# Spectra of the chosen weights: from four fp32 products to split products of rounded parts and rests, with the orders and loads redone

## The chip, the cores and the metric

One core of one Trainium2 chip (trn2) runs the whole program. The metric is the device time of one execution, in microseconds (us), as the median of three runs.

## The reference, cut to what matters

```python
def attention(Q, K, V):                  # B=8, L=256, D=1024 in 8 heads; K = V = ctx
    corr = ifft(fft(q) * conj(fft(k))).real          # along L, each of the 1024 channels alone
    w, idx = top_k(corr, 11)             # the 11 best shifts of each channel
    w = softmax(w)
    out = sum_i w_i * v[min(pos + idx_i, L - 1)]     # v shifted by each chosen shift
def ffn(x):                              # W 1024x1024, 16 experts of rank 16
    return x @ W.T + b + sum_e probs_e * (x @ A_e.T) @ B_e.T
x = x + tanh(g_xattn) * attention(layernorm(x), ctx, ctx)
x = x + tanh(g_ffn) * ffn(layernorm(x))
```

## The kernel before, in words

The work is cut into 16 units u (8 batches, 2 halves of 512 channels each), and, for the second half, into 16 row tiles j (128 rows of 1024). Fourier transforms are products with tables of cosines and sines on TensorE (PE). Folding the 256 positions around their middle makes every transform a product over 128 partitions.

A unit runs through all engines:

- `normalize_queries` (ScalarE, ACT), `fold_queries` (GpSimd, POOL) and `query_spectra` (PE, L264, 2 fp32 products into tq_ps).
- `fold_values` (POOL), `round_values` (ACT), `rest_of_values` (POOL), then `even_values` and `odd_values` on PE (L273 to L294). These are split products: table and data each stand as a rounded part (fp32r) and a rest, and part times part, rest times part and part times rest are added up in PSUM, 14 products a unit. ACT copies the results out (`copy_even_values`, `copy_odd_values`).
- `score_products`, `score_sums` (VectorE, DVE), `scores` (PE, L305), `copy_scores` (ACT), `unfold_scores`, `first_tops`, `last_tops` (DVE: the 11 best of 256 for 4 tiles), `top_softmax` and `all_exps` (ACT), `choose` (DVE, L920: keeps the chosen weights) and `fold_weights` (POOL, L1224).
- `turn_weights` (PE, L314, 8 transposes into xw_ps), `copy_weights` (ACT, L624, with the gate as scale, into wfold, which is planes 6 and 7 of WX), `even_weights` (PE, L319, L320) and `odd_weights` (PE, L324, L325): the spectra of the chosen weights, 4 fp32 products of 128x512 a unit, each of which the trace shows as 2 matmuls. `odd_weights` writes the banks that `even_products` (DVE, L929, L930) reads, so it waits for it.
- `even_products`, `constant_term` (ACT), `odd_products` (DVE, L937, L938), `product_sums` (POOL, L1230, L1231; DVE for units 0, 14, 15), `outputs` (PE, 8 matmuls in fp32) and `add_outputs` (DVE, L953 to L956), which adds to the rows in xr.

A row tile then takes `output_sums` and `output_squares` (ACT; `layer_stats` and `last_scales` on DVE for the last batch), `row_scales` (POOL), `normalize_rows` (ACT, L648), `turn_rows` (PE, L339), `round_rows` (ACT, L655), `rest_of_rows` (DVE, L978), `ffn_rounded` (PE, L352, 32 fp32r products), `ffn_rest` (L359, 16), `gated_bias` (POOL) and `add_ffn` (DVE, L985), and is stored.

`prepare_weights(n)`, 16 times, works the experts into W on PE (L253), DVE (L870), ACT (L507) and POOL (L1218), and fills gaps in the first 145 us; `ffn_rounded(0)` needs all 16.

Every engine executes its list in the order that is written out by hand, and semaphores do the waiting. In the middle of the run the lists are loops over k, so that a PE round is: even_weights(k), turn_rows, even_values(k+2), odd_weights(k), query_spectra(k+2), odd_values(k+2), ffn_rounded(k-3), scores(k+2), outputs(k), turn_weights(k+1), ffn_rest(k-3). On DVE a round is: first_tops(k), add_outputs(k-2), even_products(k-1), rest_of_rows(k-4), add_ffn(k-5), odd_products(k-1), last_tops(k), score_products(k+1), score_sums(k+1), choose(k), unfold_scores(k+1). All loads and stores are issued by SyncE's queue (SP), in order, each after its own wait: a queue entry that waits holds back what stands behind it.

The waits that matter later:

```python
def odd_weights(u, read, count):        # PE; read = p2e_done: even_products(u) has read xw_ps
    pe.wait_ge(read, count)
def row_sums(b):                        # ACT; the queries of batch b have landed
    act.wait_ge(ld_xq[b], 16)
def copy_weights(u):                    # ACT; turned, and WX free of unit u - 1
    act.wait_ge(tp_full, u + 1)
    if u > 0:
        act.wait_ge(o_full, u)
```

## Time and profile before

| what | us |
|---|---|
| three runs | 522.24, 521.5, 518.92 (median 521.5) |
| the profiled execution, its own time | 522.07 |
| its span, first to last instruction | 520.3 |
| mean granted TensorE clock | 0.968 of full |
| busy PE / DVE / POOL / ACT | 484.6 / 388.6 / 312.7 / 292.5 |

"Busy" counts the time in which at least one instruction of the engine was under way. A matmul's shown length holds its way through the array, so back-to-back matmuls overlap: what one costs is the distance between two starts. "Idle before" names what ended an engine's wait. The span leaves 1.8 us of the execution's own time outside.

### The profile page before, as it was taken

The numbers are of one execution on the slowest core, as the hardware profiler recorded it, in microseconds if no ns is written. First come the engines' busy times: TensorE is split into PE (matmuls) and PEld (weight loads), VectorE is DVE, ScalarE is ACT, GpSimd is POOL, SyncE is SP. The second block draws the span as 40 slices with busy tenths as digits, with TensorE's granted clock in tenths as the row PEclk, the third lists the DMA queues.
The fourth block names the chain that finished last, engine by engine and source line by source line (L and its number), as shares of the span: only waits on it lengthen the run. The fifth ranks groups of instructions, "written<-read, shape, count | busy, mean of one in ns | idle before, by whom it ended". The sixth has DMA issues, their size and how long they took to land.

```text
span 520.3 us, 5956 instructions
## 1 busy us (share of the span) xinstructions
PE 484.6 (93%) x1914; PEld 325.0 (62%) x1914; DVE 388.6 (75%) x705; ACT 292.5 (56%) x592; POOL 312.7 (60%) x244
## 2 busy tenths in 40 slices
PE   8796976979799999999999999999999999999696
PEld 3453443444476767676777777767767677667574
...
GB/s 255 407 414 66 0 81 122 0 1 203 122 0 1 162 122 81 0 159 125 82 1 140 144 82 1 150 79 135 1 81 1 81 10 32 42 27 14 42 40 41
DMA packets 11087, 46.13 MB, mean 89 GB/s; under 512 B 1712, under 2 KB 1712, under 8 KB 9136
## 3 DMA queue, kind: packets, MB, share of 16 engines
...
q14 instruction: 16, 0.13, 0.1%
...
## 4 chain that ended last, share of the span: by engine, by line
PE 73%; ACT 2%; POOL 2%; DVE 1%; DMA 1%; issue 1%; SPq 0%; POOLq 0%; DVEq 0%; ACTq 0%
PE fo_ps L352 24%; PE fo_ps L359 11%; PE vo_ps L331 4%; PE vo_ps L332 4%; PE tq_ps L264 4%; PE tq_ps L305 4%; PE tq_ps L339 3%; PE xw_ps L320 2%; PE xw_ps L319 2%; PE xw_ps L314 2%; PE xw_ps L324 2%; PE xw_ps L325 2%; DMA gbias<-in_b 1%; PE vo_ps L294 1%; PE vo_ps L293 1%
## 5 line engine op out<-in xcount | busy, mean ns | idle before, releaser
L352 PE MATMUL fo_ps<-w_hi,xT_r 128*128 128x512 f32 x256 | 83.4, 407 | 2.7 <-ACT xT_r L655 2.2
L352 PE MATMUL fo_ps<-w_lo_r,xT_r 128*128 128x512 f32 x256 | 81.6, 400 | 0.0
L1224 POOL TENSOR_TENSOR prob<-left 128x512 f32<-128x512 f32 x32 | 40.1, 1274 | 53.7 <-DVE left L920 53.7
L359 PE MATMUL fo_ps<-w_hi,xT_r 128*128 128x512 f32 x256 | 64.8, 405 | 0.0
L352 PEld LDWEIGHTS fo_ps<-w_hi,xT_r 128*128 128x128 f32 x256 | 48.7, 192 | 16.5 <-ACT xT_r L655 3.4
L352 PEld LDWEIGHTS fo_ps<-w_lo_r,xT_r 128*128 128x128 f32 x256 | 49.1, 192 | 12.1
L359 PEld LDWEIGHTS fo_ps<-w_hi,xT_r 128*128 128x128 f32 x256 | 47.3, 188 | 12.3 <-issue 1.9
L1207 POOL TENSOR_TENSOR KV_r<-KV,KV_r 128x1024 fp32r<-128x1024 f32 x15 | 35.8, 2388 | 30.6 <-ACT KV_r L572 30.6
L1230 POOL TENSOR_TENSOR WX<-WX 128x1024 f32<-128x1024 f32 x13 | 31.3, 2408 | 33.2 <-DVE WX L938 33.2
L624 ACT ACTIVATE WX<-xw_ps,pairs 128x1024 f32<-128x1024 f32 x16 | 17.8, 1113 | 42.3 <-PE xw_ps L314 42.3
L655 ACT ACTIVATE xT_r<-tq_ps 128x1024 fp32r<-128x1024 f32 x16 | 16.4, 1027 | 44.6 <-PE tq_ps L339 38.4
L331 PE MATMUL vo_ps<-WX,inv 128*128 128x512 f32 x64 | 33.9, 612 | 6.8 <-POOL WX L1231 4.1
L1213 POOL TENSOR_TENSOR xr<-xr,gbias 128x1024 f32<-128x1024 f32 x16 | 38.0, 2378 | 3.2 <-ACT xhat L648 3.2
L985 DVE TENSOR_TENSOR xr<-xr,fo_ps 128x1024 f32<-128x1024 f32 x16 | 19.4, 1213 | 24.8 <-PE fo_ps L359 24.8
L592 ACT ACTIVATE corr<-tq_ps 128x512 f32<-128x512 f32 x16 | 9.5, 595 | 48.5 <-PE tq_ps L305 48.5
L890 DVE TENSOR_TENSOR corr<-corr,tq_ps 128x512 f32<-128x512 f32 x16 | 11.0, 686 | 34.2 <-ACT corr L592 34.2
L929 DVE TENSOR_TENSOR WX<-xw_ps,V 128x1024 f32<-128x1024 f32 x16 | 19.6, 1224 | 20.3 <-PE xw_ps L320 10.4
L332 PE MATMUL vo_ps<-WX,inv 128*128 128x512 f32 x64 | 33.6, 607 | 0.0
L305 PEld LDWEIGHTS tq_ps<-inv,QX 128*128 128x128 f32 x256 | 30.8, 192 | 4.4 <-DVE QX L885 2.0
L305 PE MATMUL tq_ps<-inv,QX 128*128 128x128 f32 x256 | 31.4, 276 | 0.4 <-DVE QX L885 0.3
L1231 POOL TENSOR_TENSOR WX<-WX 128x1024 f32<-128x1024 f32 x13 | 31.8, 2443 | 0.0
L648 ACT ACTIVATE xhat<-xr,shift,rstd 128x1024 f32<-128x1024 f32 x16 | 19.7, 1234 | 18.5 <-POOL shift L1182 17.1
...
## 6 DMA issues: line engine op xcount, KB each, us to landing
...
```

The costliest lines, as they stand in the source:

```text
L264: mm(tq_ps[:, n, :], tab[:, c:c + P], src[:, :], start=True, stop=True).then_inc(q_full, 1)
L305: last = mm(tq_ps[:, n, cols], QX[:, plane, cols], inv[:, c:c + P], start=True, stop=True)
L331: mm(vo_ps[:, n, :], inv[:, c0:c0 + P], WX[:, p0, :], start=True, stop=False)
L332: last = mm(vo_ps[:, n, :], inv[:, c1:c1 + P], WX[:, p1, :], start=False, stop=True)
L352: mm(fo_ps[:, q, :], xT_hi[:, k, :], wt[:, k, q * HALF:(q + 1) * HALF], start=(k == 0 and wt is w_hi), stop=False)
L359: last = mm(fo_ps[:, q, :], xT_lo[:, k, :], w_hi[:, k, q * HALF:(q + 1) * HALF], start=False, stop=(k == KD - 1))
L648: nc.scalar.activation(xhat[:, :], x_tile(b, r), ACT.Identity, bias=shift[1][:, b, r:r + 1], scale=rstd[1][:, b, r:r + 1]).then_inc(xhat_d ...
L1207: ptt(KV_r[:, 0::2, :], KV[:, 0::2, :], KV_r[:, 1::2, :].bitcast(F32), ALU.subtract).then_inc(kv_lo, 1)
L1213: ptt(x_tile(j // 2, j % 2), x_tile(j // 2, j % 2), gbias[:, :], ALU.add).then_inc(gb_added, 1)
L1224: ptt(prob[:, :, f * P:(f + 1) * P], left[:, :, 0:P], left[:, :, P:L], op).then_inc(fold_step, 1)
L1230: ptt(WX[:, 0:4:2, :], WX[:, 0:4:2, :], WX[:, 1:4:2, :], ALU.add).then_inc(p2s_done, 1)
L1231: ptt(WX[:, 4:8:2, :], WX[:, 4:8:2, :], WX[:, 5:8:2, :], ALU.subtract).then_inc(p2s_done, 1)
```

## The change

In the words of the diff: `even_weights` and `odd_weights` become split products, as those of the values are already: 12 products in fp32r a unit instead of 4 in fp32. For that, the four tables are held as a rounded part and a rest (`round_weight_tables` on ACT, `rest_of_weight_tables` on DVE, once), `copy_weights` writes its output rounded, and a new DVE instruction a unit, `rest_of_turned`, takes the rest (the turned weights in PSUM times the gate, less the rounded part) into planes 2 and 3 of WX. `even_weights` waits for it (`wl_done`) and no longer for `copy_weights` alone. The table is loaded in three pieces. SP's order: the queries of batch 1 are loaded between W's rows 3 and 4, the values of batch 1 before the rows of batches 0 and 1, the queries of batches 3 and 4 one place earlier, store(6) before load_queries(7). ACT's two scrap buffers become one, with waits to match. The written-out orders of PE, ACT, DVE and POOL are redone at both ends; in the middle, PE keeps its round (from k = 8 with ffn_rounded before odd_values), and DVE's has rest_of_turned(k-1) behind first_tops(k), and score_products ahead of last_tops.

```diff
-QC, QS, WC, WS, OC, OS, IDENT = range(0, 7 * P, P)
+QC, QS = 0, P
+
+WC, WS, OC, OS, WTAB = range(0, 5 * P, P)
+IDENT = WTAB
...
-        tab = sb("tab", [P, IDENT + P])
+        tab = sb("tab", [P, 2 * P])
+        wtab_hi, wtab_lo = (sb(f"wtab_{n}", [P, WTAB], F32R) for n in ("hi", "lo"))
+        ident_sb = sb("ident_sb", [P, P])
...
-        scrap = [sb(f"scrap{n}", [P, D], BF16) for n in (1, 2)]
+        scrap = sb("scrap", [P, D], BF16)
...
-        WX = sb("WX", [P, 8, HALF])
-        wfold = WX[:, 6:8, :]
+        WX, WX_r = whole_and_split("WX", [P, 8, HALF])
+
+        wfold, wfold_lo = WX_r[:, 6:8, :], WX_r[:, 2:4, :]
         V = sb("V", [P, 2, 4, HALF])
...
+        wtab_room = xT_room[:, 0, 0:4, :].rearrange("p k n -> p (k n)")
...
-            sp.dma_start(tab[:, :], table).then_inc(ld_tab, 16)
+            sp.dma_start(tab[:, :], table[:, 0:2 * P]).then_inc(ld_tab, 16)
+            sp.dma_start(wtab_room, table[:, 2 * P:2 * P + WTAB]).then_inc(ld_wtab, 16)
+            sp.dma_start(ident_sb[:, :], table[:, 2 * P + WTAB:]).then_inc(ld_ident, 16)
...
-            for k in range(2, KD):
+            for k in range(2, 4):
                 sp.dma_start(W_sum[:, k, :], W[k * P:(k + 1) * P]).then_inc(ld_W[k], 16)
+            load_queries(1)
+            for k in range(4, KD):
+                sp.dma_start(W_sum[:, k, :], W[k * P:(k + 1) * P]).then_inc(ld_W[k], 16)
+            load_values(1)
             first_rows(0)
             first_rows(1)
-            load_queries(1)
-            load_values(1)
             load_queries(2)
             load_values(2)
+            load_queries(3)
             after_weights(2)
-            load_queries(3)
             load_values(3)
+            load_queries(4)
             store(0)
-            load_queries(4)
             load_values(4)
...
+            store(6)
             load_queries(7)
-            store(6)
             load_values(7)
...
+            def split_product(out, c, plane):
+                cols = slice(c, c + P)
+                mm(out, wtab_hi[:, cols], wfold[:, plane, :], start=True, stop=False)
+                mm(out, wtab_lo[:, cols], wfold[:, plane, :], start=False, stop=False)
+                return mm(out, wtab_hi[:, cols], wfold_lo[:, plane, :], start=False, stop=True)
+
             def even_weights(u, read, count):
+                if u == 0:
+                    pe.wait_ge(wtab_lo_done, 1)
+                pe.wait_ge(wl_done, u + 1)
                 pe.wait_ge(read, count)
-                mm(xw_ps[:, 0, :], tab[:, WC:WC + P], wfold[:, 0, :], start=True, stop=True)
-                mm(xw_ps[:, 1, :], tab[:, WS:WS + P], wfold[:, 1, :], start=True, stop=True).then_inc(we_full, 1)
+                split_product(xw_ps[:, 0, :], WC, 0)
+                split_product(xw_ps[:, 1, :], WS, 1).then_inc(we_full, 1)
 
             def odd_weights(u, read, count):
                 pe.wait_ge(read, count)
-                mm(xw_ps[:, 0, :], tab[:, OC:OC + P], wfold[:, 1, :], start=True, stop=True)
-                mm(xw_ps[:, 1, :], tab[:, OS:OS + P], wfold[:, 0, :], start=True, stop=True).then_inc(wo_full, 1)
+                split_product(xw_ps[:, 0, :], OC, 1)
+                split_product(xw_ps[:, 1, :], OS, 0).then_inc(wo_full, 1)
...
             prepare_weights(3)
+            even_values(1, vo_evac, 1)
             prepare_weights(4)
-            even_values(1, vo_evac, 1)
-            query_spectra(1, corr_done, 2)
+            odd_values(1, ve_evac, 2)
+            scores(1, qp_done, 4)
             prepare_weights(5)
-            odd_values(1, ve_evac, 2)
+            turn_weights(0)
             prepare_weights(6)
+            query_spectra(2, corr_done, 4)
+            even_weights(0, wl_done, 1)
             prepare_weights(7)
-            scores(1, qp_done, 4)
-            prepare_weights(8)
-            turn_weights(0)
-            even_weights(0, wf_done, 1)
-            prepare_weights(9)
-            prepare_weights(10)
             odd_weights(0, p2e_done, 2)
             even_values(2, vo_evac, 2)
-            query_spectra(2, corr_done, 4)
+            turn_weights(1, p2o_done, 2)
+            prepare_weights(8)
             outputs(0, ve_evac, 3)
-            turn_weights(1, p2o_done, 2)
-            even_weights(1, wf_done, 2)
+            prepare_weights(9)
+            even_weights(1, wl_done, 2)
+            scores(2, qp_done, 6)
             odd_values(2, x1_step, 3)
-            scores(2, qp_done, 6)
             odd_weights(1, p2e_done, 4)
...
+            for k in range(8, 12):
+                even_weights(k, wl_done, k + 1)
                 turn_rows(k - 3, corr_done, 2 * (k + 2))
                 even_values(k + 2, x1_step, 3 * k)
                 odd_weights(k, p2e_done, 2 * (k + 1))
                 query_spectra(k + 2, ft_lo, k - 2)
+                ffn_rounded(k - 3)
                 odd_values(k + 2, ve_evac, k + 3)
-                ffn_rounded(k - 3)
                 scores(k + 2, qp_done, 2 * (k + 3))
                 outputs(k, vo_evac, k + 3)
...
             turn_weights(13, p2o_done, 26)
+            turn_rows(10, corr_done, 30)
             ffn_rest(9)
-            even_weights(13, wf_done, 14)
-            turn_rows(10, corr_done, 30)
+            even_weights(13, wl_done, 14)
             even_values(15, x1_step, 39)
             odd_weights(13, p2e_done, 28)
             query_spectra(15, ft_lo, 11)
             ffn_rounded(10)
+            outputs(13, ve_evac, 16)
+            turn_weights(14, p2o_done, 28)
             scores(15, qp_done, 32)
             ffn_rest(10)
+            even_weights(14, wl_done, 15)
             turn_rows(11, corr_done, 32)
-            outputs(13, ve_evac, 16)
-            turn_weights(14, p2o_done, 28)
+            odd_values(15, x1_step, 42)
+            odd_weights(14, p2e_done, 30)
             ffn_rounded(11)
-            even_weights(14, wf_done, 15)
             ffn_rest(11)
-            turn_rows(12, ft_lo, 12)
-            odd_weights(14, p2e_done, 30)
-            odd_values(15, x1_step, 42)
-            ffn_rounded(12)
             outputs(14, vo_evac, 16)
             turn_weights(15, p2o_done, 30)
+            turn_rows(12, ft_lo, 12)
+            even_weights(15, wl_done, 16)
+            ffn_rounded(12)
+            odd_weights(15, p2e_done, 32)
             turn_rows(13, ft_lo, 13)
-            even_weights(15, wf_done, 16)
             ffn_rest(12)
-            odd_weights(15, p2e_done, 32)
+            outputs(15, x1_step, 45)
             ffn_rounded(13)
-            outputs(15, x1_step, 45)
             ffn_rest(13)
...
-            def row_sums(b):
+            def row_sums(b, read, count):
                 act.wait_ge(ld_xq[b], 16)
+                act.wait_ge(read, count)
                 for r in range(2):
                     if r == 1:
                         act.wait_ge(sum_done, 2 * b)
-                    else:
-                        act.wait_ge(sq_done, 2 * b - 1)
-                    nc.scalar.activation(scrap[0][:, :], xq_sb[:, r, :], ACT.Identity, scale=-1.0 / D,
...
+            def round_weight_tables():
+                act.wait_ge(ld_wtab, 16)
+                nc.scalar.activation(wtab_hi[:, :], wtab_room, ACT.Copy).then_inc(wtab_hi_done, 1)
...
             first_sum()
             first_squares()
+            round_weight_tables()
             normalize_queries(0)
             round_values(0)
             round_table()
+            normalize_queries(1)
             copy_even_values(0)
-            normalize_queries(1)
-            prepare_weights(0)
             copy_scores(0)
             round_values(1)
+            prepare_weights(0)
+            copy_odd_values(0)
             prepare_weights(1)
-            copy_odd_values(0)
-            prepare_weights(2)
+            row_sums(1, sq_done, 1)
+            row_squares(1, sum_done, 3)
             copy_even_values(1)
-            row_sums(1)
-            row_squares(1)
             top_softmax(0)
             all_exps(0)
-            double_last(1)
             copy_scores(1)
...
+            def rest_of_weight_tables():
+                dve.wait_ge(wtab_hi_done, 1)
+                tt(wtab_lo[:, :], wtab_room, wtab_hi[:, :].bitcast(F32), ALU.subtract).then_inc(wtab_lo_done, 1)
+
+            def rest_of_turned(u):
+                dve.wait_ge(wf_done, u + 1)
+                stt(out=wfold_lo[:, :, :], in0=xw_ps[:, :, :], scalar=g_t[:, 0:1], in1=wfold[:, :, :].bitcast(F32),
+                    op0=ALU.mult, op1=ALU.subtract).then_inc(wl_done, 1)
...
+            rest_of_weight_tables()
             score_products(0)
             score_sums(0)
+            fold_values(1)
             prepare_weights(0)
-            fold_values(1)
+            unfold_scores(0)
             prepare_weights(1)
+            first_tops(0)
             prepare_weights(2)
-            unfold_scores(0)
-            prepare_weights(3)
-            first_tops(0)
-            prepare_weights(4)
             last_tops(0)
-            prepare_weights(5)
             score_products(1)
             score_sums(1)
+            prepare_weights(3)
+            choose(0)
+            prepare_weights(4)
+            unfold_scores(1)
+            prepare_weights(5)
+            first_tops(1)
+            rest_of_turned(0)
+            last_tops(1)
+            even_products(0)
+            choose(1)
...
+            for k in range(6, 12):
                 first_tops(k)
+                rest_of_turned(k - 1)
                 add_outputs(k - 2)
                 even_products(k - 1)
                 rest_of_rows(k - 4)
                 add_ffn(k - 5)
                 odd_products(k - 1)
+                score_products(k + 1)
                 last_tops(k)
-                score_products(k + 1)
                 score_sums(k + 1)
                 choose(k)
...
+            score_products(15)
+            choose(14)
+            score_sums(15)
+            add_outputs(13)
+            rest_of_turned(14)
             unfold_scores(15)
-            choose(14)
+            add_ffn(10)
+            even_products(14)
+            first_tops(15)
             rest_of_rows(11)
-            add_ffn(10)
-            add_outputs(13)
-            first_tops(15)
-            even_products(14)
-            rest_of_rows(12)
-            add_ffn(11)
+            odd_products(14)
             last_tops(15)
-            odd_products(14)
             product_sums(14)
             choose(15)
+            rest_of_turned(15)
+            add_ffn(11)
+            add_outputs(14)
             even_products(15)
-            add_ffn(12)
-            add_outputs(14)
+            layer_stats(14)
+            rest_of_rows(12)
             odd_products(15)
             product_sums(15)
-            layer_stats(14)
+            add_ffn(12)
+            add_outputs(15)
             rest_of_rows(13)
-            add_outputs(15)
             layer_stats(15)
             last_scales()
...
+            for k in range(10, 15):
                 rest_of_values(k)
                 fold_queries(k)
+                gated_bias(k - 5)
+                product_sums(k - 2)
+                if k % 2 == 0:
+                    row_scales((k - 3) // 2)
+                fold_weights(k - 1)
                 if k % 2 == 1:
                     query_scales((k + 1) // 2)
-                gated_bias(k - 5)
-                product_sums(k - 2)
-                fold_weights(k - 1)
                 fold_values(k + 1)
-                if k % 2 == 0:
-                    row_scales((k - 3) // 2)
-            rest_of_values(12)
-            fold_queries(12)
-            gated_bias(7)
-            product_sums(10)
-            fold_weights(11)
-            row_scales(4)
-            fold_values(13)
-            rest_of_values(13)
-            fold_queries(13)
-            query_scales(7)
-            gated_bias(8)
-            product_sums(11)
-            fold_weights(12)
-            fold_values(14)
-            fold_queries(14)
-            rest_of_values(14)
-            gated_bias(9)
-            product_sums(12)
-            fold_weights(13)
-            row_scales(5)
-            fold_values(15)
             rest_of_values(15)
             fold_queries(15)
             gated_bias(10)
             product_sums(13)
             fold_weights(14)
             row_scales(6)
+            fold_weights(15)
             gated_bias(11)
             gated_bias(12)
-            fold_weights(15)
```

## Rows read from the trace of the kernel before

**Rows 1.** The page's busy times, shares of the span and counts.
```profile
PE 484.6 (93%) x1914; PEld 325.0 (62%) x1914; DVE 388.6 (75%) x705; ACT 292.5 (56%) x592; POOL 312.7 (60%) x244
```
**Rows 2.** Stages (us): length, busy (count) of PE, PEld, DVE, ACT, POOL, clock, DMA.
```profile
240.00:280.00 40.00, 40.00 (x167) 27.75 (x166) 34.87 (x64) 26.03 (x58) 29.02 (x22) 1.00 0.24 80
...
480.00:500.00 20.00, 15.68 (x56) 12.18 (x55) 4.57 (x9) 3.39 (x3) 5.63 (x4) 0.74 0.07 27
```
**Rows 3.** Timeline of PE in one round: start, length, line, operands, count.
```profile
339.63 1.95 PE L305 MATMUL tq_ps<-inv,QX 128*128 128x128 f32 x16
...
345.64 3.98 PE L359 MATMUL fo_ps<-w_hi,xT_r 128*128 128x512 f32 x16
349.45 1.02 PE L319 MATMUL xw_ps<-WX,tab 128*128 128x512 f32 x2
...
352.51 0.39 PE L275 MATMUL vo_ps<-KV_r,vtab_hi 128*128 128x512 f32 x1
352.74 0.40 PE L277 MATMUL vo_ps<-KV_r,vtab_hi 128*128 128x512 f32 x1
...
353.89 1.07 PE L324 MATMUL xw_ps<-WX,tab 128*128 128x512 f32 x2
...
355.66 1.02 PE L264 MATMUL tq_ps<-eq,tab 128*128 128x512 f32 x2
...
366.23 1.95 PE L305 MATMUL tq_ps<-inv,QX 128*128 128x128 f32 x16
```
**Rows 4.** Timeline of DVE in the same round.
```profile
342.24 0.69 DVE L890 TENSOR_TENSOR corr<-corr,tq_ps 128x512 f32<-128x512 f32 x1 [3.28 <-ACT corr L592]
...
348.15 1.20 DVE L953 TENSOR_TENSOR xr<-xr,vo_ps 128x1024 f32<-128x1024 f32 x1
...
351.43 1.23 DVE L929 TENSOR_TENSOR WX<-xw_ps,V 128x1024 f32<-128x1024 f32 x1 [0.75 <-issue]
352.57 1.22 DVE L930 TENSOR_TENSOR WX<-xw_ps,V 128x1024 f32<-128x1024 f32 x1
```
**Rows 5.** Timeline of ACT in the same round: the copy of the turned weights.
```profile
345.92 1.12 ACT L624 ACTIVATE WX<-xw_ps,pairs 128x1024 f32<-128x1024 f32 x1 [1.50 <-PE xw_ps L314]
```
**Rows 6.** Groups by line, DVE: count, busy, mean ns of one, idle before.
```profile
L978 DVE TENSOR_TENSOR xT_r<-tq_ps,xT_r 128x1024 fp32r<-128x1024 f32 x16 | 19.5, 1218 | 11.8 <-ACT xT_r L655 11.8
...
L870 DVE SCALAR_TENSOR_TENSOR w_lo<-w_lo,pairs,fo_ps 128x512 f32<-128x512 f32 x16 | 11.8, 738 | 0.2 <-PE fo_ps L253 0.2
```
**Rows 7.** Timelines of ACT and DVE near the start.
```profile
38.66 1.06 ACT L528 ACTIVATE scrap<-xq_sb 128x1024 bf16<-128x1024 f32 x1 [1.95 <-DMA xq_sb<-in_xq]
...
43.45 0.19 ACT L598 ACTIVATE heads<-top 128x4 f32<-128x4 f32 x1
...
36.07 1.41 DVE L908 MAX8 top<-left 128x8 f32<-128x256 f32 x4
...
47.90 1.23 DVE L920 SCALAR_TENSOR_TENSOR left<-left,prob 128x1024 f32<-128x1024 f32 x1 [3.13 <-ACT prob L617]
```
**Rows 8.** Timeline of PE in the first 146 us: waits, and matmuls behind them.
```profile
75.81 1.12 PE L319 MATMUL xw_ps<-WX,tab 128*128 128x512 f32 x2 [1.21 <-ACT WX L624]
76.77 1.02 PE L320 MATMUL xw_ps<-WX,tab 128*128 128x512 f32 x2
...
134.42 1.12 PE L319 MATMUL xw_ps<-WX,tab 128*128 128x512 f32 x2 [2.81 <-ACT WX L624]
135.38 1.83 PE L320 MATMUL xw_ps<-WX,tab 128*128 128x512 f32 x2
...
145.44 0.63 PE L352 MATMUL fo_ps<-w_hi,xT_r 128*128 128x512 f32 x2
```
**Rows 9.** The chain that ended last, its end: start, us, engine, output, line.
```profile
466.94 7.46 PE fo_ps L352 x32
476.98 0.87 PE vo_ps L332 x2
...
484.77 1.98 PE tq_ps L339 x8
487.85 10.44 PE fo_ps L352 x32
```

469 lines of the change are left out of this document (287 added, 182 removed).

## The prediction

> **What bounds the kernel now.** I read the page's busy times first: PE is at work for 484.6 of 520.3 us and no other engine for more than 388.6 [rows 1]. An average hides the stages, so next the windows: from 240 to 280 us PE is busy for 40.00 of 40.00 us at full clock, DVE for 34.87 [rows 2]. PE is the bound there, and DVE has some 5 us of air in 40. Then the timeline of one PE round, from the start of one `scores` (339.63) to the next (366.23): 26.60 us without a wait [rows 3]. Both ends look otherwise: PE waits for chains through the other engines [rows 7, 8], and behind some of the waits its clock is at half; in the window from 480 to 500 us the granted clock is 0.74 and PE is busy for 15.68 of 20 us [rows 2].
>
> All sums below are made against the profiled execution (522.1 us: 520.3 of span and 1.8 around it). The median of the runs is 521.5, so I take 0.5 off at the end.
>
> **What a product costs, and what the split saves.** Lengths overlap; the distance of starts counts. `even_weights` starts at 349.45; with its neighbours, four fp32 products of 128x512 take 0.86 us each: `odd_weights` to `query_spectra` is 353.89 to 355.66, 1.77 for two, which holds 0.05 of restart behind a wait [rows 3]. An fp32r product of the same size takes 0.23 (352.51 to 352.74) [rows 3]. Three for one are 0.70 against 0.86; 12 for 4 are 2.80 against 3.44 (3.49 with the restart), so a unit saves 0.65 us of PE, 16 units 10.4 us. That is the most that the split itself can give.
>
> The Trainium skill ("FP8 and Floating Point Precision") says that true fp32 goes through the array in 4 passes, and ("TensorE: Matmul & The Clock Gate", on the warm array) that N=512 starts every 215.7 ns. By these the pair would be 0.86 against 0.65 and the saving 0.22 a product, 14 us in all, where the rows give 0.16; the rows decide.
>
> **What is added.** `rest_of_turned` on DVE, 16 times: 1024 elements, PSUM and SBUF in, fp32r out. The trace lacks this form. Its nearest rows are L978 (same operands, no scale: 1218 ns) and L870 (same operation, half the size: 738 ns) [rows 6]. The starts of L929 and L930, as long, lie 1.14 apart [rows 4]. I take 1.14 for what it holds DVE and keep 1.10 to 1.35 as bounds. In all 18 us on DVE, and once each some 0.6 to 0.7 us on ACT and DVE for rounding the tables, under the first loads.
>
> **The middle of the run (units 5 to 13, nine rounds).** Does PE get its 0.65 a round? Follow the loop that closes over DVE, from the start of `scores` at 339.63. DVE begins `unfold_scores` 2.61 later (342.24), runs that and `first_tops` until `add_outputs` at 348.15 (5.91), is free at 350.68, waits 0.75 for PE, and does `even_products` from 351.43 to 353.79; PE's `odd_weights` follows at 353.89 [rows 3, 4]. Now put `rest_of_turned` behind `first_tops`. Its input is ready: `copy_weights` runs from 345.92 to 347.04 [rows 5]. It ends at 348.15 + 1.2 = 349.35, just as PE, which covers the copy and the rest with `ffn_rest` (345.64 to 349.45), wants it [rows 3]. So its own wait costs PE nothing. But `add_outputs` starts 1.14 later and `even_products` stands right behind it, and the 0.75 of air is not enough: 2.61 + 5.91 + 1.14 + 2.44 (add_outputs) + 2.36 (even_products) + 0.10 = 14.56 from `scores` to `odd_weights`, where it was 14.26. From there PE needs 12.34 less 0.29 (two products, split) = 12.05 to the next `scores`. The new round is 26.61 by this loop; PE's own work is 26.60 - 0.65 = 25.95. The loop decides, and the gain of the middle is lost: 0 us, with PE idle some 0.65 a round in one or two short waits, ahead of even_values and odd_weights. Moving `score_products` ahead of `last_tops` and `ffn_rounded` ahead of `odd_values` changes nothing in this loop. Bounds: -5.9 (nine times 0.65, if the handovers are shorter than I count) and +3 (0.3 a round, if the added instruction takes 1.35 and a handover 0.1 more).
>
> **The start (to ffn_rounded(0), now at 145.44 [rows 8]).** Before, DVE was done with the first `first_tops` at 37.48, but ACT stood at `row_sums(1)` until its queries landed (38.66), came to `top_softmax(0)` at 43.45, and `choose(0)` began at 47.90 [rows 7]. After, these queries are issued ahead of half of W and all rows, so ACT does its sums earlier and `top_softmax(0)` starts at about 38.5; with the same 4.45 to `choose`, and one prepare_weights on DVE in between, `choose(0)` comes at 43.6, 4.3 early. SP pays with later rows of batches 0 and 1, which wait behind values(1) for folds at about 29 us; they are first read near 70. Three `prepare_weights` less stand on PE ahead of `turn_weights(0)`. Against it, `rest_of_turned(0)` waits behind first_tops(1). I walked the new lists on, each instruction at its group's mean and each wait at its last releaser: `ffn_rounded(0)` comes at about 135, 10 early, of which 2.6 are split products (four units), and most of the rest is that the walk knows no half clock. The walk still holds five PE waits of 2 to 4 us. Behind the wait of 2.81 at 134.42, a product took 1.83 where its like took 1.02 at 76.77 [rows 8]; an estimate of two such groups for each slow stretch makes its price 1.6 us. I take 4 off for such stretches: -6, with bounds of 0 and -10.
>
> **The end (from scores(14)).** Before, the last batch's normalisation hangs on `outputs(15)`: from its end (476.98 + 0.87 = 477.85) over add_outputs, layer_stats, last_scales and normalize_rows to turn_rows(14) at 484.77 it is 6.9 us, covered by ffn_rest(13) alone (3.7). PE waits for 3.2, and then ffn_rounded(14) takes 10.44 where ffn_rounded(12) took 7.46, and turn_rows 1.98 for 0.87: 4.1 more at half clock [rows 9]. After, ffn_rounded(13) stands behind outputs(15) too: 11.2 us of cover for a chain that rest_of_rows(13) lengthens to about 8. Both losses go (7.3), and three units save 1.9. What is late next: everything of unit 15 ahead of it. turn_weights(15), copy_weights, rest_of_turned, even_weights(15) now follow each other with only turn_rows(12) between, a wait of some 1.9 us, as copy and rest (2.4) lie bare; and product_sums(14) is late for outputs(14) by 0.3. So -9.2 + 2.2 = -7; for a slow stretch behind the 1.9 wait I take -6.5, bounds -3 and -8.
>
> **Other edits.** One scrap buffer: all its users are on ACT, in order, so the waits are met when they come. SP's other moves: each load is behind events that come ahead of its need. 0, bounds 0 and +1.
>
> Sum: 522.1 - 6 + 0 - 6.5 = 509.6, less 0.5: **509.5 us** (rounded up from 509.1 for handovers that a walk misses).
>
> **The rivals.**
> - *PE stays the bound in the middle.* For it: PE has no wait there now and the loop wins by 0.65 only on paper. Against: the 0.75 of air against 1.14 is measured. Then -5.9: 503.5.
> - *The start gives nothing but its products.* For it: every list there is new, and DVE is the busier for it. Then -2.6 instead of -6, or 0: 513 to 515.5.
> - *Other side: the clock falls every round.* The new waits of PE in the middle, small as they are, recur nine times. Where the clock falls behind one in each round, the price is 1.6 us, 14.8 in all: 524, slower than before; at four or five rounds out of nine the gain is halved, from eight on it is gone. Against it: behind a wait of 1.21 at 75.81 the next product took its full-clock 1.02, and only behind 2.81 did it fall [rows 8]. The Trainium skill has a rule that speaks for this rival ("TensorE: Matmul & The Clock Gate", on a second failure mode, psum-queue cycling): frequent micro-idles between groups of matmuls make the clock swing even where no gap is long. No row here bears that out for waits under 1 us.
> - *Nothing comes of it.* The loop over DVE is 0.3 longer and both ends keep half of what I give them, with a new wait at each: 516.5 to 522.
>
> **How the numbers follow.** About 1% (5.2 us) is what a measurement of this kernel can tell from no change. Forecast (505.5 to 513) 0.50; PE-bound middle 0.13; start without gain 0.16; clock falls each round 0.07; nothing 0.14. The forecast, the first two rivals and a sliver of the last are faster by over 1% (under 516.3): 0.80. Within 1%: 0.13. Slower: 0.07. The range leaves out the clock rival and the tails: 501.5 to 518.5.
>
> **What would show it.** Right: in the middle, a round of about 26.6 us between two scores, PE idle some 0.65 in it, DVE busy for 36 to 37 of 40 us; products of the spectra 0.23 apart; rest_of_turned at 1.2 us with add_outputs right behind; choose(0) near 44 and ffn_rounded(0) near 139; no wait of 3 us ahead of turn_rows(14). Wrong: a round of 26.0 (first rival), a granted clock under 1.00 in the windows from 160 to 440 (third), ffn_rounded(0) after 143 (second), or a new wait of over 3 us in the last 80 us.

## The result, and the profile after

The changed kernel takes 517.19 us (median of 12 executions; 515.85 to 518.37), the kernel before, run beside it, 519.79 (also 12; 518.92 to 522.24). The ratio is 0.9943, with a 95% interval of 0.9930 to 0.9957: 0.6% faster, which is within the 1% that the prediction counted as the same. The forecast was 509.5 us.

The page's busy times of the kernel after:

```profile
PE 474.3 (92%) x1978; PEld 332.6 (65%) x1978; DVE 416.1 (81%) x722; ACT 293.7 (57%) x593; POOL 319.6 (62%) x244
```

PE is busy for 10.3 us less than before [rows 1], and DVE for 27.5 more. The 10.3 is no clean measure of the saving, because a product at half clock counts as longer: between a second profiled execution of each kernel the difference is 8.5 (482.4 and 473.9). On DVE some 20 of the 27.5 are `rest_of_turned` (16 times 1272 ns, each overlapping its neighbours a little) and 1.8 the one `rest_of_weight_tables`. The others are no new work: DVE instructions got longer, `choose` by 4.5 and the second half of `score_sums` by 3.9 in their sums of lengths. Stages of the kernel after, columns as in [rows 2]:

```profile
160.00:200.00 40.00, 36.58 (x150) 25.91 (x150) 37.23 (x52) 24.39 (x57) 29.11 (x21) 0.96 0.30 105
240.00:280.00 40.00, 39.84 (x175) 29.07 (x174) 36.62 (x62) 27.56 (x61) 28.62 (x20) 1.00 0.29 104
480.00:500.00 20.00, 17.77 (x84) 14.19 (x83) 4.89 (x4) 3.18 (x3) 4.52 (x2) 1.00 0.13 52
```

In the middle PE still looks busy all the time, and the rounds below show that it is not the bound any more: between 240 and 280 it is busy for 39.84 though its work of a round shrank by 0.65 (a shown length holds the way through the array, so small gaps don't show). Near the end the clock is whole, where it was 0.74. The bad stage is the first one, 36.58 of 40 us with a clock of 0.96.

**One round of the middle.** PE's timeline after, the stretch that answers to [rows 3]:

```profile
340.18 1.95 PE L319 MATMUL tq_ps<-inv,QX 128*128 128x128 f32 x16
...
346.19 3.98 PE L384 MATMUL fo_ps<-w_hi,xT_r 128*128 128x512 f32 x16
350.12 0.47 PE L335 MATMUL xw_ps<-WX_r,wtab_hi 128*128 128x512 f32 x1
...
354.74 0.50 PE L335 MATMUL xw_ps<-WX_r,wtab_hi 128*128 128x512 f32 x1
...
356.25 1.02 PE L278 MATMUL tq_ps<-eq,tab 128*128 128x512 f32 x2
```

The next `scores` starts at 366.81: a round of 26.63 us. From `scores` to `odd_weights` (L335 at 354.74) it is 14.56, and `odd_weights` to `query_spectra` is 1.51 for the two split products, 1.77 before. DVE's timeline of the same round, answering to [rows 4]:

```profile
348.71 1.27 DVE L1101 SCALAR_TENSOR_TENSOR WX_r<-xw_ps,pairs,WX_r 128x1024 fp32r<-128x1024 f32 x1
349.89 1.21 DVE L1021 TENSOR_TENSOR xr<-xr,vo_ps 128x1024 f32<-128x1024 f32 x1
...
352.34 1.22 DVE L997 TENSOR_TENSOR WX<-xw_ps,V 128x1024 f32<-128x1024 f32 x1
353.47 1.22 DVE L998 TENSOR_TENSOR WX<-xw_ps,V 128x1024 f32<-128x1024 f32 x1
```

`rest_of_turned` (L1101) holds DVE for 1.18 (start to start), `add_outputs` stands right behind it, and `even_products` (L997, L998) follows with no air: the 0.75 before it in [rows 4] is gone. The page's chain that ended last, by engine, now runs through DVE for 30% of the span:

```profile
PE 57%; DVE 30%; ACT 4%; issue 4%; DMA 2%; POOL 2%; SPq 1%; DVEq 0%; ACTq 0%; POOLq 0%
```

**Where the time went.** The starts of `scores` on PE cut a run into three parts. From the profiled executions, and from a second one of each kernel:

```
us                          before   after    second before   second after
start, to scores(5)         152.91   148.88   151.80          150.64
scores(5) to scores(14)     239.92   244.56   239.96          243.10
scores(14) to the end       127.5    121.2    125.1           121.2
span                        520.3    514.6    516.9           514.9
```

Both ends are shorter, by 4.0 and 6.3 us in the first pair and 1.2 and 3.9 in the second. The middle is longer, by 4.6 and 3.1. Round by round (scores(5) to scores(6), and so on):

```
before        27.12 26.60 26.60 26.60 26.60 26.60 26.60 26.60 26.60
after         29.81 28.15 26.81 26.64 26.62 26.63 26.64 26.63 26.63
second after  29.77 26.74 26.82 26.63 26.63 26.63 26.63 26.63 26.62
```

The steady rounds are as before, 26.63 for 26.60. The loss lies in the round into scores(6), and in the first pair in the one behind it as well. DVE's timeline there, after:

```profile
170.88 1.22 DVE L1006 TENSOR_TENSOR WX<-xw_ps,V 128x1024 f32<-128x1024 f32 x1
172.01 0.92 DVE L952 TENSOR_TENSOR QX<-QX 128x512 f32<-128x512 f32 x1
172.86 5.78 DVE L953 TENSOR_TENSOR QX<-QX 128x512 f32<-128x512 f32 x1
178.56 1.21 DVE L988 SCALAR_TENSOR_TENSOR left<-left,prob 128x1024 f32<-128x1024 f32 x1
```

The second half of `score_sums(6)` (L953) takes 5.78 us, where the same instruction takes 0.68 in the steady rounds. GpSimd (POOL) at that time, after:

```profile
171.09 1.30 POOL L1323 TENSOR_TENSOR KV<-KV,vl 128x512 f32<-128x512 f32 x1
172.33 1.07 POOL L1325 COPY KV<-vl 1x512 f32<-1x512 f32 x1
173.38 2.41 POOL L1352 TENSOR_TENSOR WX<-WX 128x1024 f32<-128x1024 f32 x1
175.75 2.33 POOL L1353 TENSOR_TENSOR WX<-WX 128x1024 f32<-128x1024 f32 x1
```

It works without a gap from `fold_values(7)` (L1323, L1325) through `product_sums(4)` (L1352, L1353). L1353 ends at 178.08 and L953 at 178.64, 0.56 later, which is nearly its usual length: it seems to have stood still until GpSimd was through. Both operands of L953 lie in SBUF. PE waits for it, from its timeline after:

```profile
178.69 2.55 PE L319 MATMUL tq_ps<-inv,QX 128*128 128x128 f32 x16 [2.83 <-DVE QX L953]
181.03 1.91 PE L356 MATMUL vo_ps<-WX,inv 128*128 128x512 f32 x2
```

Behind the wait `outputs(4)` takes 1.91 for the 1.02 of full clock. In the second execution the wait was as long and the clock stayed:

```profile
180.41 2.05 PE L319 MATMUL tq_ps<-inv,QX 128*128 128x128 f32 x16 [2.80 <-DVE QX L953]
182.30 1.02 PE L356 MATMUL vo_ps<-WX,inv 128*128 128x512 f32 x2
```

So the wait costs 2.8 each time, and the slow clock behind it 1.4 in some executions (28.15 against 26.74 in the next round; the granted clock from 178 to 186 us is 0.79 and 1.00). Such hold-ups are not new with the change: in the kernel before, the second half of `score_sums(5)` (L885 at 149.81) took 2.90.

The Trainium skill ("SBUF — State Buffer", on the two separate sides of SBUF) says that VectorE, in an instruction with two SBUF inputs, and GpSimd, in one that reads SBUF, contend for a shared pair of ports, that the one which starts first has it for its whole instruction, and that the other blocks. The trace agrees on who is held up, and adds that the loser can lose several times in a row: L953 began while L1325 ran, and L1352 and L1353 still went ahead of it. That it is the ports is the page's account; the trace shows the lengths.

**The start**, after, on ACT and DVE, answering to [rows 7]:

```profile
32.64 1.04 ACT L574 ACTIVATE scrap<-xq_sb 128x1024 bf16<-128x1024 f32 x1
...
38.38 0.20 ACT L645 ACTIVATE heads<-top 128x4 f32<-128x4 f32 x1
```

```profile
43.08 1.22 DVE L988 SCALAR_TENSOR_TENSOR left<-left,prob 128x1024 f32<-128x1024 f32 x1
...
58.65 2.86 DVE L988 SCALAR_TENSOR_TENSOR left<-left,prob 128x1024 f32<-128x1024 f32 x1
...
94.28 2.69 DVE L988 SCALAR_TENSOR_TENSOR left<-left,prob 128x1024 f32<-128x1024 f32 x1
```

`row_sums(1)` no longer waits for its queries, `choose(0)` starts at 43.08 (47.90 before), and `choose(1)` and `choose(2)` take 2.86 and 2.69 for 1.22. Behind `choose(1)` DVE goes on without a gap to `odd_products(0)`, for which PE waits 1.97 us (DVE, then PE):

```profile
63.23 1.21 DVE L1006 TENSOR_TENSOR WX<-xw_ps,V 128x1024 f32<-128x1024 f32 x1
...
64.58 1.06 PE L330 MATMUL xw_ps<-ident_sb,prob 128*128 128x128 f32 x8 [1.97 <-DVE WX L1006]
```

`ffn_rounded(0)` and the end, after, answering to [rows 8, 9], from PE's timeline:

```profile
141.34 0.70 PE L377 MATMUL fo_ps<-w_hi,xT_r 128*128 128x512 f32 x2
...
452.54 0.47 PE L335 MATMUL xw_ps<-WX_r,wtab_hi 128*128 128x512 f32 x1 [1.75 <-DVE WX_r L1101]
...
484.93 0.73 PE L377 MATMUL fo_ps<-w_hi,xT_r 128*128 128x512 f32 x2 [1.11 <-ACT xT_r L706]
```

The wait of 3.2 us ahead of turn_rows(14) has gone, and with it the half clock behind it. In place of it stands the wait for `rest_of_turned(15)`, 1.75.

### The profile page after: what moved, and what is told of

The parts are those of the page before. It is cut to its first block, busy times and chain, and to the rows that moved or that the text cites. A ratio compares the mean times of both kernels' runs of the same rounds, so it can differ in the third digit from the quotient of the medians.

```text
span 514.6 us, 6136 instructions
## 1 busy us (share of the span) xinstructions
PE 474.3 (92%) x1978; PEld 332.6 (65%) x1978; DVE 416.1 (81%) x722; ACT 293.7 (57%) x593; POOL 319.6 (62%) x244
## 4 chain that ended last, share of the span: by engine, by line
PE 57%; DVE 30%; ACT 4%; issue 4%; DMA 2%; POOL 2%; SPq 1%; DVEq 0%; ACTq 0%; POOLq 0%
PE fo_ps L377 22%; PE fo_ps L384 6%; PE tq_ps L319 5%; PE vo_ps L356 3%; PE vo_ps L357 3%; PE tq_ps L278 3%; DVE left L973 3%; DVE WX L998 3%; PE xw_ps L335 3%; DVE WX_r L1101 3%; DVE top L976 2%; DVE WX L997 2%; PE xw_ps L336 2%; PE xw_ps L337 2%; DMA xT<-in_table 2%
## 5 line engine op out<-in xcount | busy, mean ns | idle before, releaser
L377 PE MATMUL fo_ps<-w_lo_r,xT_r 128*128 128x512 f32 x256 | 80.4, 395 | 0.0
L1352 POOL TENSOR_TENSOR WX<-WX 128x1024 f32<-128x1024 f32 x13 | 31.3, 2407 | 34.2 <-DVE WX L1006 34.2
L671 ACT ACTIVATE WX_r<-xw_ps,pairs 128x1024 fp32r<-128x1024 f32 x16 | 17.9, 1117 | 44.1 <-PE xw_ps L330 39.1
L335 PE MATMUL xw_ps<-WX_r,wtab_hi 128*128 128x512 f32 x64 | 28.1, 440 | 13.3 <-DVE WX_r L1101 6.4
L356 PE MATMUL vo_ps<-WX,inv 128*128 128x512 f32 x64 | 34.8, 626 | 4.3 <-ACT V L633 3.1
L319 PE MATMUL tq_ps<-inv,QX 128*128 128x128 f32 x256 | 32.8, 283 | 4.9 <-DVE QX L953 4.8
L958 DVE TENSOR_TENSOR corr<-corr,tq_ps 128x512 f32<-128x512 f32 x16 | 11.0, 685 | 29.8 <-ACT corr L639 29.8
L357 PE MATMUL vo_ps<-WX,inv 128*128 128x512 f32 x64 | 33.9, 613 | 0.0
L1353 POOL TENSOR_TENSOR WX<-WX 128x1024 f32<-128x1024 f32 x13 | 31.2, 2397 | 0.0
L1283 POOL TENSOR_SCALAR rstd<-rstd 128x2 f32<-128x2 f32 x15 | 4.5, 301 | 41.3 <-ACT scrap L601 15.7
L335 PEld LDWEIGHTS xw_ps<-WX_r,wtab_hi 128*128 128x128 f32 x64 | 12.1, 189 | 25.8 <-DVE WX L998 13.2
```

The costliest lines, as they stand in the source:

```text
L319: last = mm(tq_ps[:, n, cols], QX[:, plane, cols], inv[:, c:c + P], start=True, stop=True)
L335: mm(out, wtab_hi[:, cols], wfold[:, plane, :], start=True, stop=False)
L356: mm(vo_ps[:, n, :], inv[:, c0:c0 + P], WX[:, p0, :], start=True, stop=False)
L357: last = mm(vo_ps[:, n, :], inv[:, c1:c1 + P], WX[:, p1, :], start=False, stop=True)
L377: mm(fo_ps[:, q, :], xT_hi[:, k, :], wt[:, k, q * HALF:(q + 1) * HALF], start=(k == 0 and wt is w_hi), stop=False)
L1352: ptt(WX[:, 0:4:2, :], WX[:, 0:4:2, :], WX[:, 1:4:2, :], ALU.add).then_inc(p2s_done, 1)
```

## The experiments

Ratios are to the kernel before, run beside each; the changed kernel's is 0.9943. Where a row of rounds is given, it runs from scores(5) to scores(14).

**Keeping GpSimd off score_sums(6).** GpSimd holds `product_sums(4)` back until DVE is through.

```diff
             fold_values(7)
+            pool.wait_ge(qs_done, P1_STEPS * 7)
             product_sums(4)
```

> The changed kernel with one wait more: GpSimd starts product_sums(4) only after VectorE has finished score_sums(6). In the changed kernel's trace the second score_sums(6), two operands in SBUF, takes 5.78 us where its like takes 0.68, while GpSimd works through fold_values(7) and product_sums(4) without a gap; scores(6) waits 2.83 us for it and runs at half clock. Theory A (the two engines block each other when both read SBUF, and VectorE loses each handover as long as GpSimd has work): the instruction falls to 0.7 to 1.8 us, scores(6) no longer waits, outputs(4) waits about 1.4 us for the later product_sums(4), the stretch from scores(5) to scores(7) falls from 57.96 to about 54.5, and the whole gains 2.5 to 3.5 us on the changed kernel, to about 514. Theory B (the long instruction is a wait of VectorE for something else that falls in its record): it stays near 5 us and the whole is 1 to 2 us slower than the changed kernel.

Measured: 515.14 us, ratio 0.9911 (0.9890 to 0.9932). DVE and then POOL, in this kernel:

```profile
174.70 1.09 DVE L953 TENSOR_TENSOR QX<-QX 128x512 f32<-128x512 f32 x1
178.95 2.71 DVE L988 SCALAR_TENSOR_TENSOR left<-left,prob 128x1024 f32<-128x1024 f32 x1 [3.16 <-ACT prob L664]
```

```profile
175.87 2.39 POOL L1352 TENSOR_TENSOR WX<-WX 128x1024 f32<-128x1024 f32 x1 [0.63 <-DVE QX L953]
178.23 2.35 POOL L1353 TENSOR_TENSOR WX<-WX 128x1024 f32<-128x1024 f32 x1
```

L953 takes 1.09, and the round 26.83: the hold-up was what made it 29.8. But the next round is 28.05, at full clock. Its price is `outputs(4)`, which waits for the sums that GpSimd now makes later, as was expected. PE:

```profile
180.63 1.13 PE L356 MATMUL vo_ps<-WX,inv 128*128 128x512 f32 x2 [1.14 <-POOL WX L1353]
```

The same GpSimd work also holds up `choose(5)` (L988, 2.71), but PE reaches `turn_weights(5)` only 0.1 us late for it. The cause of the long round is shown. The time fell by 2.0, less than the 2.5 to 3.5 expected.

**The middle without rests.** Units 5 to 12 leave `rest_of_turned` out, and PE multiplies the rounded weights a second time in place of the rest, so that its work is the same and the rests' share of the spectra is missing.

```diff
+NO_REST = range(5, 13)
...
             def rest_of_turned(u):
+                if u in NO_REST:
+                    return
```

> The changed kernel without rest_of_turned in units 5 to 12, all 12 products kept: the third product of each pair reads the rounded weights in place of their rest, so the output lacks that correction and has the rounded part twice. Theory A (the middle is bound by the loop over VectorE, which rest_of_turned lengthens by 1.14 to 1.2 us a round): PE runs without waits from unit 7 on, a round between two scores falls from 26.63 to 25.95 us, and with the rounds of units 5 and 6 eased too the whole gains 5 to 7 us on the changed kernel, to about 511. Theory B (the middle's waits come from PE's own order or from the products): the round stays at 26.6 and the time within 1 us of the changed kernel's.

Measured: 513.92 us, ratio 0.9897 (0.9877 to 0.9917). Rounds 29.79, 28.13, 26.65, 26.36, 25.94, 25.93, 25.93, 25.94, 26.19. The four rounds of 25.93 or 25.94 are the 25.95 of PE's own work, 0.66 below the 26.60 of the kernel before: here the split's 0.65 a round can be read. The loop over DVE is the bound of the steady middle. The whole gained 3.3 us and not the 5 to 7 expected, because the first two rounds stayed long.

**Fewer products on PE.** `even_weights` has 2 products in place of 6; those with the rests are left out.

```diff
-                split_product(xw_ps[:, 0, :], WC, 0)
-                split_product(xw_ps[:, 1, :], WS, 1).then_inc(we_full, 1)
+                mm(xw_ps[:, 0, :], wtab_hi[:, WC:WC + P], wfold[:, 0, :], start=True, stop=True)
+                mm(xw_ps[:, 1, :], wtab_hi[:, WS:WS + P], wfold[:, 1, :], start=True, stop=True).then_inc(we_full, 1)
```

> The changed kernel with even_weights cut from 6 products to 2 (the two with a rest are left out, in all units; the output lacks them): 0.93 us of PE's work less a round. Theory A (loop over VectorE, in which even_weights does not lie): the round stays at 26.6 us, PE is only idle longer ahead of even_values and odd_weights; the whole gains 0 to 3 us, and what it gains comes from the two ends. Theory B (PE's work is the bound of the middle): the round falls by 0.9 to 25.7, and the whole gains 8 us or more on the changed kernel.

Measured: 516.31 us, ratio 0.9940 (0.9921 to 0.9959), the changed kernel's within its interval, with steady rounds of 26.63. 0.93 us less of PE a round are worth nothing in the middle.

**The rest in the kernel before.** The kernel before also works out the rest, into planes nobody reads, and `even_weights` waits for it; products stay fp32.

```diff
             for k in range(5, 14):
                 first_tops(k)
+                spare_rest(k - 1)
```

> The kernel before, products in fp32 as they were, with one instruction more on VectorE in units 4 to 12: the same form as rest_of_turned, behind first_tops, written to planes of WX that are free then, and even_weights waits for it. Theory A (loop over VectorE): PE's own work in a round is 26.60 us, the loop is 14.26 - 0.75 + 1.14 to 1.2 + 12.34 = 27.0 us, so the round grows to 26.9 to 27.1 and nine rounds make the whole 3 to 5 us slower than before. Theory B (the 0.75 us of air on VectorE, or a shorter handover, covers it): the round stays at 26.6 and the time within 1 us of before.

Measured: 525.91 us, ratio 1.0139 (1.0112 to 1.0166). Eight rounds are 26.95 each, as 14.56 + 12.34 = 26.90 has it. The one into scores(6) is 31.25, where the kernel before has 27.12, and makes the loss 6.2 us, more than the 3 to 5 expected. PE, in this kernel:

```profile
163.16 2.05 PE L322 MATMUL xw_ps<-WX,tab 128*128 128x512 f32 x2 [2.81 <-DVE WX L1032]
165.00 1.77 PE L323 MATMUL xw_ps<-WX,tab 128*128 128x512 f32 x2
```

In this round the old list of PE has only `turn_rows` between `turn_weights` and `even_weights`, so the wait for the added rest (L1032) lies bare: 2.81 us where the kernel before waits 0.33 for the copy, and half clock behind it. The changed kernel's list has `ffn_rest` there and no such wait.

**Loads as they were.** Queries and values of batch 1 are loaded behind the first rows again.

```diff
-            load_queries(1)
             for k in range(4, KD):
                 sp.dma_start(W_sum[:, k, :], W[k * P:(k + 1) * P]).then_inc(ld_W[k], 16)
-            load_values(1)
             first_rows(0)
             first_rows(1)
+            load_queries(1)
+            load_values(1)
```

> The changed kernel with one part of SyncE's order undone: the queries and values of batch 1 are loaded behind the rows of batches 0 and 1 again. ScalarE has row_sums(1) ahead of top_softmax(0) in its list, so if the early load is what brought choose(0) forward, choose(0) comes 4 us later than in the changed kernel (43 to 44), near 47 to 48, and the stretch to scores(5) (148.9 in the changed kernel) grows by 2 to 4 us; the whole would be 519 to 521. Rival (the reordered lists of ScalarE and VectorE did it and the load is hidden): choose(0) and scores(5) move by under 1 us and the time stays within 1 us of the changed kernel's.

Measured: 523.86 us, ratio 1.0090 (1.0058 to 1.0123), 6.7 us above the changed kernel. ACT, in this kernel:

```profile
40.56 1.06 ACT L574 ACTIVATE scrap<-xq_sb 128x1024 bf16<-128x1024 f32 x1 [6.82 <-DMA xq_sb<-in_xq]
...
46.31 0.20 ACT L645 ACTIVATE heads<-top 128x4 f32<-128x4 f32 x1
```

Its wait of 6.82 us stands ahead of `top_softmax(0)`, and `choose(0)` comes at 50.76, later than the 47 to 48 expected and than the 47.90 of the kernel before. The time is above the expected 519 to 521 too. Without the early load more than the whole gain of the change is lost. That shows that the new lists need it, not what it would bring to the old ones.

**outputs(15) late.** `outputs(15)` stands behind `ffn_rounded(13)` again.

```diff
-            outputs(15, x1_step, 45)
             ffn_rounded(13)
+            outputs(15, x1_step, 45)
```

> The changed kernel with the end of PE's order undone in one place: outputs(15) behind ffn_rounded(13), as before. Theory A (the end's gain is that ffn_rounded(13) covers the chain from outputs(15) over the last batch's scales to turn_rows(14)): a wait of 3 to 4 us comes back ahead of turn_rows(14), the clock falls behind it in some or all executions at 3 to 4 us more, and the time rises by 3 to 7.5 us over the changed kernel's, to 520 to 524. Theory B (the end's gain lies in the split products and other orders): under 1.5 us.

Measured: 524.74 us, ratio 1.0091 (1.0070 to 1.0112), 7.5 us above the changed kernel. PE:

```profile
483.61 5.54 PE L384 MATMUL fo_ps<-w_hi,xT_r 128*128 128x512 f32 x16 [3.77 <-DVE xT_r L1046]
```

A wait of 3.77 comes, but not where it was expected: it stands ahead of `ffn_rest(13)`, for `rest_of_rows(13)` (L1046), which the new list of DVE has behind `add_outputs(15)`, and there is none ahead of turn_rows(14). Behind it `ffn_rest` takes 5.54 for 3.98, and `ffn_rounded(13)` waits 1.66 for `add_ffn(12)`. So the experiment shows that with DVE's new list `outputs(15)` must come early; it is no return to the old end, where the wait of 3.2 was another one. That this one has gone is read from the traces of before and after.

**The new orders with fp32 products.** Lists, loads and `rest_of_turned` of the changed kernel; the spectra are fp32 products of the turned weights, and the rest goes unread. The unrounded tables are loaded besides.

```diff
-                mm(out, wtab_hi[:, cols], wfold[:, plane, :], start=True, stop=False)
...
+                return mm(out, wtab32[:, cols], wfold[:, plane, :], start=True, stop=True)
```

> The changed kernel's orders, loads and rest_of_turned, but the spectra as 4 fp32 products of the unrounded weights, as before (the rest is computed and not used; the table's rest goes to a scratch place). Theory A (a loop over VectorE holds odd_weights but not even_weights): the round is 26.63 + 0.29 = 26.9 us, nine rounds cost 2.6 us more than in the changed kernel, and seven units at the ends up to 0.65 each, so 3 to 7 us on the changed kernel, 520 to 524: the orders alone would not beat the kernel before. Theory B (the products' form is hidden everywhere): under 1.5 us.

Measured: 522.27 us, ratio 1.0056 (1.0035 to 1.0078); rounds 30.47, 28.62, 27.15, then 26.94 to 26.97. Inside the new lists the split is worth some 5 us of its 10.4, and lists and loads without it don't beat the kernel before. The long rounds into scores(6) and scores(7) are here too, with `score_sums(6)` at 5.78 and a PE wait of 2.82, so they come with the lists and not with the products.

**Giving DVE's loop its air back.** Half of `first_tops` (four MAX8) moves behind `add_ffn`, out of the loop, for units 6 to 13, and ACT's `copy_even_values` ahead of `top_softmax`.

```diff
                 add_ffn(k - 5)
+                second_tops(k)
                 odd_products(k - 1)
```

> A version that should beat both: the changed kernel with the last four maxima of first_tops taken out of VectorE's loop in units 6 to 13 (they come behind add_ffn), and ScalarE copying the even values ahead of top_softmax so that it does not wait for them. The full computation. Theory A (loop over VectorE): 1.3 us leave the loop, PE becomes the bound, the round falls from 26.63 to 25.95, the whole gains 5 to 6 us on the changed kernel, to 511 to 512. Rival (the moved maxima make something else late, as choose or the odd products for product_sums): the round falls by less than 0.3 or grows.

> The version with the maxima moved, and GpSimd waiting with product_sums(4) for score_sums(6) as well. If the two losses are independent, the gains add: 5.5 plus 3 us on the changed kernel, to 508 to 509. If the blocked score_sums(6) is only one form of a delay that moves elsewhere, less than 1.5 us on top of the version without the wait.

Measured: 514.97 us, ratio 0.9911 (0.9894 to 0.9928), and with GpSimd's wait of the first experiment 512.06, 0.9854 (0.9833 to 0.9876). Rounds of the first: 29.79, 26.46, 25.96, 27.47, 25.96, 26.31, 26.30, 26.05, 26.55. Some come down to PE's own work, 25.96, others meet the next limit, and the gain on the changed kernel is 2.2 where 5 to 6 was expected. GpSimd's wait adds 2.9, near the 3 expected. In the round of 27.47 the limit is GpSimd:

```profile
245.63 0.50 PE L287 MATMUL vo_ps<-KV_r,vtab_hi 128*128 128x512 f32 x1 [1.29 <-POOL KV_r L1336]
```

**Orders of its own for unit 5.** The kernel with half of `first_tops` moved, without GpSimd's wait, and at unit 5 the burst goes elsewhere: `product_sums(4)` ahead of `fold_values(7)` on GpSimd, `score_sums(6)` behind `last_tops(5)` on DVE, `all_exps(5)` ahead of `round_values(7)` on ACT.

```diff
-            fold_values(7)
             product_sums(4)
             fold_weights(5)
             row_scales(1)
+            fold_values(7)
```

> The version with the maxima moved, and the order around unit 5 redone on three engines in place of the wait: VectorE does odd_products(4) first and score_sums(6) behind last_tops(5), GpSimd does product_sums(4) and fold_weights(5) ahead of fold_values(7), ScalarE does all_exps(5) ahead of round_values(7). Neither score_sums(6) nor choose(5) should meet a busy GpSimd. If the two instructions that GpSimd blocks are what cost the rounds from scores(5) to scores(7) (29.8 + 28.1 us; 26.8 + 28.0 with the wait alone), the two rounds fall to 52.5 to 53.5 together and the whole comes to 509 to 511. Rival (fold_values(7), now later, makes even_values(7) late): they stay at 54.8 or above and the time at 512.

Measured: 511.36 us, ratio 0.9847 (0.9825 to 0.9869), rounds 27.72, 26.36, 25.96, 27.43, then 25.94 to 26.64. DVE:

```profile
173.04 0.68 DVE L953 TENSOR_TENSOR QX<-QX 128x512 f32<-128x512 f32 x1
173.64 1.22 DVE L992 SCALAR_TENSOR_TENSOR left<-left,prob 128x1024 f32<-128x1024 f32 x1
```

Neither `score_sums(6)` (L953) nor `choose(5)` (L992) is held up, and the two rounds take 54.08, between the two forecasts, where they took 56.25 in the kernel with the split `first_tops` alone. Against making GpSimd wait (54.78, 512.06 us) the moves gain 0.7, which lies within the intervals: neither way is shown to be the better.

**Is choose(2)'s hold-up part of the start's shortfall?** On GpSimd, in the changed kernel:

```diff
+            fold_weights(2)
             prepare_weights(5)
             prepare_weights(6)
-            fold_weights(2)
```

> The changed kernel with one move on GpSimd: the sums of choose(2)'s weights stand ahead of two rests of W (in the changed kernel those two ran from 93.36 to 95.9 us while choose(2), which has both operands in SBUF, took 2.69 from 94.28). Theory A (VectorE instructions with both operands in SBUF are held up while GpSimd works, and part of the start's missing gain lies there): choose(2) takes 1.2 to 1.5 us, the sums start 1.4 to 1.6 earlier, turn_weights(2) and everything of unit 2 behind it 1.0 to 1.6 earlier, scores(3) begins 1 to 1.6 earlier and the time is 0.5 to 1.5 us below the changed kernel's (about 515.2 to 516.2 against 516.7). Rival B (the waits of the start hang on the order of the lists and on ACT, and choose(2)'s length is covered): choose(2) shorter, but the starts of scores(3) and scores(4) within 0.3 us of the changed kernel's, and the same time.

Measured: 517.26 us, ratio 0.9960 (0.9944 to 0.9977). DVE:

```profile
94.45 1.22 DVE L988 SCALAR_TENSOR_TENSOR left<-left,prob 128x1024 f32<-128x1024 f32 x1
97.20 1.23 DVE L947 TENSOR_TENSOR QX<-tq_ps,V 128x1024 f32<-128x1024 f32 x1 [1.53 <-ACT V L627]
...
99.59 1.70 DVE L952 TENSOR_TENSOR QX<-QX 128x512 f32<-128x512 f32 x1
101.21 1.75 DVE L953 TENSOR_TENSOR QX<-QX 128x512 f32<-128x512 f32 x1
```

`choose(2)` takes 1.22, and DVE then waits 1.53 for ACT: its hold-up had been covered, as the rival said. Worse, the two rests of W now run from 98.20 beside `score_sums(3)`, which takes 1.70 + 1.75 for 0.69 + 0.68 (`fold_values(4)` begins within the second), and scores(3) to scores(4) takes 26.61 for the 25.41 of the changed kernel. My theory fell for `choose(2)`: what a hold-up costs depends on what stands behind the instruction. The hold-up of `choose(1)`, 1.64 us with PE's wait of 1.97 behind it, was not tried.

**Two moves, and one.** On the kernel with its own orders for unit 5: the move just told, and `gated_bias(4)` behind `fold_queries(9)`; then the latter alone.

```diff
-            gated_bias(4)
             rest_of_values(9)
             fold_queries(9)
+            gated_bias(4)
```

> The kernel with orders of its own for unit 5, with two more moves on GpSimd: the one for choose(2), and gated_bias(4) behind fold_queries(9). Theory A (the long round from scores(8) to scores(9), 27.43 us, is even_values(9) waiting for rest_of_values(9), which stood behind gated_bias(4) and fold_values(9)): that round comes to 25.9 to 26.4, the start gives 0.5 to 1.5, and the time is 509 to 510.3 us against 511.4. Rival B (rest_of_values(9) is late because of its copy on ACT, not because of gated_bias(4)): that round stays above 27, and the time is 510.3 to 511.4.

> The kernel with orders of its own for unit 5, and of the two moves only gated_bias(4) behind fold_queries(9). Theory A (the two moves of the last kernel worked against each other: the one in the middle saved its 1.04 us, the one at the start lost about as much, as its rests of W now hold up score_sums(3)): scores(3) to scores(4) back at 24.1 us, scores(8) to scores(9) 26.4, and 510.0 to 510.7 us. Rival B (the start's rounds differ from run to run whatever the order): scores(3) to scores(4) anywhere from 24 to 27, and 510.7 to 511.5.

Measured: 511.17 us with both, ratio 0.9841 (0.9822 to 0.9859); 510.08 with the latter alone, ratio 0.9797 (0.9774 to 0.9820). The round into scores(9) is 26.39 in both, 27.43 without. scores(3) to scores(4) is 26.60 with the move at the start, 24.61 without, and 24.11 to 25.59 in every other trace with the changed kernel's start: the move lost there what the other won, though 510.08 and 511.17 are medians of few executions. With both, the time is the rival's (510.3 to 511.4) and the round that of my theory. The last is the fastest kernel of this study, some 10 us below the kernel before.

## Why the prediction was wrong

The forecast was 509.5, the time 517.19: 7.7 us. Against the profiled executions the three terms of the sum were -6, 0 and -6.5, and came out as -4.0, +4.6 and -6.3 (6.8 us too little). The rest is that the profile after lies 0.8 below its median, and 0.1 of rounding. In the second pair of executions they are -1.2, +3.1 and -3.9, so all three were forecast too well, and which is worst depends on the pair. The time lies inside the stated 501.5 to 518.5 only because that range holds most of the rivals too.

- **What a product costs, and what the split saves: right.** Rounds without the rests, where PE is the bound, take 25.94 for 26.60. That PE's busy time fell by 10.3 for the forecast 10.4 is in part luck: it fell by 8.5 in the second pair. What was asked of the split in the middle was right too: no gain while DVE sets the round.
- **The loop over DVE: right.** Forecast 26.61, measured 26.63, with 14.56 from `scores` to `odd_weights` in both. The experiment without rests shows it from the other side (25.94), the one with fewer products too. The rival that PE stays the bound is refuted.
- **"Moving score_products ahead of last_tops and ffn_rounded ahead of odd_values changes nothing in this loop", and the middle at 0: this step failed.** It holds for the loop. But the nine rounds were all priced as the steady one, and the first has a list of its own, new on DVE and GpSimd. There `fold_values(7)` and `product_sums(4)` came to run beside `score_sums(6)`. The forecast has no term for that; the instruction took 5.78 for its usual 0.68, and the round 3.2 more than the loop's. With 1.4 for half clock behind the wait, in some executions, the middle is 4.6 longer, beyond my upper bound of 3; without it it is 3.1. The experiments with GpSimd's wait and with its work moved away show the cause.
- **The start: its first step right, the size too large.** `choose(0)` came at 43.08 (forecast 43.6), `top_softmax(0)` at 38.38 (about 38.5), and with these lists the load is the reason: without it 6.7 us are lost. Yet `ffn_rounded(0)` came at 141.34 and 143.08 in the two executions and not near 139, and scores(5) 4.0 and 1.2 earlier than before. In the nine traces with this start it lies between 148.49 and 150.71, where the kernel before has 151.80 and 152.91, so some 3 us is the usual gain: the rival in which the start gives only its products (-2.6) came nearer than the forecast of -6. The walk gave every instruction its mean and took each wait at its last releaser. Hold-up of `choose(2)` is not the cause; that of `choose(1)` may be a part, and the cause is open.
- **The end: right against the profiled execution (-6.3 for -6.5), too large for the second (-3.9).** The wait ahead of turn_rows(14) went, and 1.75 came for the forecast 1.9. But 2.4 us of the half clock that I priced at 4.1 were that execution's own: in a second one of the kernel before the granted clock from 480 to 500 us was 0.91, not 0.74. The near hit of -6.3 is in that part luck.
- **The base.** The profiled execution of the kernel before (522.1) lay 2.3 us above the median of the kernel in the end (519.8). I took off 0.5, and gave 0.4 of it back in rounding. Most of the difference is that half clock.
- **Tables.** `rest_of_weight_tables` took 1.75 on DVE, not the 0.6 to 0.7 forecast; what it cost the whole was not tried.
- **The clock rival: refuted for the middle.** Rounds with PE idle some 0.65 kept the clock at 1.00, in all steady rounds. By the sign that the prediction gave (a clock under 1.00 between 160 and 440 us) the 0.96 from 160 to 200 would speak for it, but that stands behind the one wait of 2.83.
- **The case "nothing comes of it" (0.14)** has the time (516.5 to 522), and in the second pair nearly its ends, which keep 5.1 of 12.5. Its middle is not what happened: the loop is 0.03 longer and not 0.3.
